# Variance matmuls over 128 columns, and one more warm-up matmul, in a modulated feed-forward kernel

## What was changed

The moving operand of a variance matmul is a view that reads the same two columns 64 times over, so it has 128 columns, and its PSUM output is 128 columns wide; only the first two are read afterwards. One matmul more is run behind the wait for the first half of W (4 in place of 3).

```diff
-WAKE = 22, 3
+WAKE = 22, 4
+WIDE = P
@@
         def var_bank(m):
-            return bank[KD * m][:, 0:B]
+            return bank[KD * m][:, 0:WIDE]
@@
-                act.activation(of_tile(root, m), var_bank(m), ACT.Sqrt, bias=eps[:]).then_inc(root_made, 1)
+                act.activation(of_tile(root, m), var_bank(m)[:, 0:B], ACT.Sqrt, bias=eps[:]).then_inc(root_made, 1)
@@
-                dve.tensor_scalar(of_tile(var, m), var_bank(m), EPS, None, ALU.add).then_inc(var_made, 1)
+                dve.tensor_scalar(of_tile(var, m), var_bank(m)[:, 0:B], EPS, None, ALU.add).then_inc(var_made, 1)
@@
                 pe.wait_ge(w2_made, kt + 1)
+                ys2_wide = ys2[:, None, kt * B:(kt + 1) * B].broadcast_to([P, WIDE // B, B])
                 for m in range(KD):
-                    mm = pe.matmul(var_bank(m), w2[:, kt, m * P:(m + 1) * P], ys2[:, kt * B:(kt + 1) * B],
+                    mm = pe.matmul(var_bank(m), w2[:, kt, m * P:(m + 1) * P], ys2_wide,
                                    start=(kt == 0), stop=(kt == KD - 1))
```

## The computation

```
ys  = cond / sqrt(256)                                  # cond: (16, 256)
d   = rsqrt(einsum('bi,io->bo', ys*ys, W*W) + 1e-8)     # the "variance", W: (256, 256)
h   = einsum('bsi,io->bso', x * ys[:, None, :], W) * d[:, None, :]   # x: (16, 256, 256)
h   = concat([h, -h], -1)
h   = relu(s0 * h @ sign(k0)) * 2                       # k0: (512, 1024) booleans, sign is +1 or -1
h   = relu(s1 * h @ sign(k1)) * 2                       # k1: (1024, 1024)
out = x + s2 * h @ sign(k2)                             # k2: (1024, 256)
```

## The kernel as it stood

| what | before |
|---|---|
| time, median of 3 runs | 61.8 us (61.55 to 61.81) |
| span of the profiled execution, slowest core (core 5) | 59.3 us |
| spans of cores 0 to 7 | 56.1, 57.2, 59.2, 58.8, 57.7, 59.3, 57.6, 59.3 us |
| TensorE busy with matmuls, core 5 | 55.5 us, 94% of the span |
| share of the chain that ended last: the layers (L352) | 71% |
| share of that chain: transfers of x | 9% |
| share of that chain: projections (L301) | 8% |
| granted TensorE clock, mean of a core | 0.992 to 1.000 |

### One profiled run, no edit

The page is one execution under the profiler, slowest core; times in us unless marked ns, Lnnn a source line. Parts: engine busy times, 40 slices in busy tenths (PEclk is TensorE's granted clock), DMA queues, the critical chain, the costliest instruction groups (busy, mean ns, idle before and its releaser), DMA issues.

```text
span 59.3 us, 672 instructions; the slowest of 8 cores (56.1 to 59.3 us)
## 1 busy us (share of the span) xinstructions
PE 55.5 (94%) x265; PEld 46.7 (79%) x265; DVE 20.2 (34%) x43; ACT 14.2 (24%) x26; POOL 14.3 (24%) x20
## 2 busy tenths in 40 slices
PE   4999999999999999999999999999999999999910
PEld 5968788897788888888888888888888888899900
DVE  0042259169999950401304022040310404042130
ACT  5422225334665700404012040210403004000000
POOL 1053000999999995000000000000000000000000
PEclk9999999999999999999999999999999999999999
DMA  0697999880000000000000000000000000003302
GB/s 0 171 64 140 272 329 221 249 311 15 0 0 11 0 0 0 0 0 0 0 0 0 0 0 0 0 0 0 0 0 11 0 0 0 0 0 130 126 10 88
DMA packets 2162, 3.18 MB, mean 54 GB/s; under 512 B 240, under 2 KB 1008, under 8 KB 2160
## 3 DMA queue, kind: packets, MB, share of 16 engines
q1 hardware_dynamic: 2160, 3.15, 20.0%
HBM read 2.63 MB, written 0.52 MB: 53 GB/s over the span
## 4 chain that ended last, share of the span: by engine, by line
PE 79%; DMA 9%; DVE 3%; SPq 2%; ACT 1%; issue 1%
PE bank L352 71%; DMA x_sb<-in_x_dram 9%; PE bank L301 8%; DVE wt L251 2%; SPq L140 1%; ACT h_hi L203 1%; DVE y_sb L288 1%; DVE h_lo L257 1%; SPq L141 1%
## 5 line engine op out<-in xcount | busy, mean ns | idle before, releaser
L352 PE MATMUL bank<-h_hi,wt 128*128 128x512 f32 (+1 forms) x100 | 23.8, 373 | 0.1
L352 PE MATMUL bank<-h_lo,wt 128*128 128x512 f32 (+1 forms) x100 | 23.7, 372 | 0.0
L352 PEld LDWEIGHTS bank<-h_hi,wt 128*128 128x128 f32 x100 | 17.8, 188 | 3.6 <-DVE wt L251 0.3
L352 PEld LDWEIGHTS bank<-h_lo,wt 128*128 128x128 f32 x100 | 17.8, 188 | 3.3
L276 DVE SCALAR_TENSOR_TENSOR h_lo<-bank,h_hi 128x512 fp32r<-128x512 f32 x8 | 5.5, 692 | 23.3 <-ACT h_hi L212 23.3
L176 POOL TENSOR_SCALAR wt<-k_sb,twice_sign,minus_sign 128x1024 fp32r<-128x1024 uint8 x8 | 10.8, 1363 | 5.5 <-DMA k_sb<-in_k_dram 5.5
L212 ACT ACTIVATE h_hi<-bank 128x512 fp32r<-128x512 f32 x8 | 4.8, 599 | 24.2 <-PE bank L352 24.2
L301 PE MATMUL bank<-x_sb,w_mod 128*128 128x256 f32 x16 | 6.9, 607 | 0.1
L301 PEld LDWEIGHTS bank<-x_sb,w_mod 128*128 128x128 f32 x16 | 4.8, 317 | 1.2 <-DMA x_sb<-in_x_dram 0.2
L209 ACT ACTIVATE h_hi<-bank 128x512 fp32r<-128x512 f32 x8 | 4.7, 598 | 3.2 <-PE bank L352 1.9
L272 DVE SCALAR_TENSOR_TENSOR h_lo<-bank,h_hi 128x512 fp32r<-128x512 f32 x8 | 4.9, 678 | 0.0
(11 more groups left out here) (27 smaller groups left out, 10.9 us busy)
## 6 DMA issues: line engine op xcount, KB each, us to landing
k_sb<-in_k_dram SPq DMA_DIRECT2D x7, 256.0 KB, 7.6
x_sb<-in_x_dram SPq DMA_DIRECT2D x2, 128.0 KB, 4.0
x_sb<-in_x_dram SPq DMA_DIRECT2D x1, 256.0 KB, 5.5
out_dram<-y_sb SPq DMA_DIRECT2D x1, 256.0 KB, 2.0
out_dram<-y_sb SPq DMA_DIRECT2D x2, 128.0 KB, 2.0
small_sb<-in_small_dram SPq DMA_DIRECT2D x1, 131.5 KB, 2.5
small_sb<-in_small_dram SPq DMA_DIRECT2D x1, 128.0 KB, 4.0
```

Source lines behind the costliest of these rows:

```text
L352: mm = pe.matmul(sums, weights[kt], h[part][:, kt, a:z], start=(part == 0 and kt == 0), stop=(part == 1 and kt == kts - 1))
```

## A guess before measuring

The prediction took TensorE to bound the end, with variance matmuls and projections ahead of 42 us of dense matmuls. From 61.8 us, 2.0 us saved on the twelve records and 0.3 us added gave 60.1 us, range 59.2 to 61.3.

## On the chip

New time over old: 0.967, so faster.

| what | before | changed |
|---|---|---|
| time, median | 61.79 us (61.55 to 61.81, 4 runs) | 59.71 us (59.04 to 60.76, 4 runs) |
| ratio | | 0.967, 95% interval 0.959 to 0.975 |
| slowest core's span, profiled execution | 59.3 us | 58.9 us |
| spans of cores 0 to 7, profiled execution | 56.1, 57.2, 59.2, 58.8, 57.7, 59.3, 57.6, 59.3 us | 58.9, 57.8, 56.4, 55.9, 57.4, 55.9, 56.1, 56.9 us |

The change is 3.3% faster. The profiled execution of the changed kernel is its slowest, at 60.76 us, so its span of 58.9 us says less of the gain than the table of times does; its cores one by one say more. Of the four executions two took 59.04 and 59.13 us, two 60.29 and 60.76 us; in each of these two a single core stood out, with a span of 58.5 and of 58.9 us. In every execution on record, of every kernel here, the time is the slowest core's span plus 1.75 to 1.86 us.

The account below looks back on a forecast made before the run.

Parts of the forecast that it names:

- a rise at 4 to 6 us: TensorE on slow cores: filling the stretch behind the warm-ups raises the rate then, shrinking the slowest core's twelve records by 2.0 us.
- the rivals: Experiments' other explanations: the extra warm-up matmul, only the data's landing, or the variance's width in itself; no chances given.
- The rate behind a granted clock of 1.00: Projection weight loads: 190 ns on core 0, median 337 ns on core 5, read as higher and lower rate.
- The price: TensorE ahead of the projections: one warm-up matmul, 0.11 us, and wider columns, at most 0.5 us, partly hidden.
- VectorE's fold of the first layer's weights: The fold behind h_lo, 0.97 us in the chain, may give back 0.2 us.
- the place where the twelve records start: Last twelve projection records on core 5 begin when x lands at 7.39 us; faster work ahead saves nothing more.
- the sum: Core 5's saving and cost applied to the kernel time: 61.8 - 2.0 + 0.3 = 60.1 us.
- a core that rises late: Projections on such a core keep part of the old time; no separate size given.
- any wider operand would do: Variance matmuls, 32-column test: any width above two makes all cores rise by 6 us, time 59.0 to 60.3 us; no chance.
- the width of the variance is the whole cause: Variance matmuls, constant-matmul tests: width itself matters, not streaming; 61.5 to 62.4 us, then 62.3 to 63.5 us; no chance.

## Looking back

### Why the prediction was right, and where a step of it was not

**The main cause.** The kernel is faster because its variance matmuls, which follow the warm-ups directly, now stream 128 columns instead of 2, and TensorE's rate therefore rises before or during the first projections on nearly all cores, where in the profiled execution before all but one rose only between about 8 and 12 us. With the wide columns alone the kernel took 59.62 us against 61.93 us (ratio 0.963, 0.955 to 0.972), with the whole change 59.71 us against 61.79 us. With the wide columns alone none of 32 core spans over four executions was above 58 us, where 63 of 104 were before. With the further warm-up matmul alone the kernel took 61.42 us against 61.93 us (ratio 0.999, 0.993 to 1.004), with 59 of 88 spans above 58 us: that half of the change does nothing that could be measured.

**The sign and the mechanism.** The prediction said that a rise at 4 to 6 us would shrink the last twelve projection records of the slowest core by 2.0 us. On that core they went from 4.85 to 2.82 us, with weight loads of 190 ns at the median instead of 337 ns. Before, one core of eight was through these records within 3.1 us, afterwards seven, and eight with the wide columns alone. That it is the streaming which counts, and not the width of the variance as such, is supported and not settled, as told under the rivals below.

The Trainium skill, "TensorE: Matmul & The Clock Gate", section "What's actually happening", says that the slow clock is the default and that activity lifts it. The trace agrees: in the kernel before, seven of the eight cores begin the projections with weight loads of 335 ns at the median, and the loads behind the rise take 190 ns.

**The rate behind a granted clock of 1.00.** The prediction read the rate from the durations, though the granted clock read 1.00 on the fast and on the slow core of the kernel before. The changed kernel bears that out: in a stretch where the granted clock read 0.50 the same weight loads took 337 ns, which is what the slowest core of the kernel before showed at the median while its clock read 1.00. The same page of the Trainium skill, section "Seeing it yourself", warns that the recorded clock events can be unreliable on this chip; here the row misses the state before the first rise.

**The price.** It was put at 0.3 us net, with 0.5 us as the bound for one widened pair and 0.11 us for the warm-up matmul. A widened pair cost 0.22 us at the low rate (1.20 against 0.98 us; by the start of the work behind it 0.99 against 0.85 us) and 0.10 us at the high one (0.71 against 0.61 us), less than half of the bound; that weight load hides the rest is argued and was not measured by itself. Of the 0.2 us that the prediction let VectorE's fold of the first layer's weights give back, about 0.1 us came: on the core that was slowest before, the end of the projections and the start of the dense part lie 1.9 us apart, 2.0 us before, and the fold is not in the chain any more.

**What failed: the place where the twelve records start.** The prediction let them start at 7.39 us, when x landed on the slowest core, and concluded that faster work ahead of them saves nothing. In the execution after, that core started them at 6.59 us, 0.85 us earlier than before, and its dense part 3.0 us earlier, where the sum had 2.0 us for the records; another core was the slowest. Elsewhere the wait was there as forecast: another core of that execution waited 0.83 us for x and started them at 7.80 us. When x and W land differs from execution to execution and from core to core, and the sum of one core's trace was no more than a typical case.

**What failed: a core that falls back.** The prediction counted a core that rises late, not one that rises and falls again. In the profiled execution of the changed kernel the slowest core had risen, idled 2.04 us for the second half of W, fell to a granted clock of 0.50, and took 4.05 us for the twelve records; its span was 58.9 us where the fastest cores had 55.9 us. With the warm-up matmul alone three cores rose early and fell back likewise. In the traces only cores that fell back have a mean granted clock below 0.98 (0.968 to 0.970). By that mark falling back was common before the change (21 of 104 core spans) and is rare with wide columns (1 of 64, with the whole change and the wide columns alone); whether the columns themselves prevent it was not tested. The one fall explains the execution of 60.76 us; that of 60.29 us left no trace. That 60.1 us forecast and 59.71 us measured lie so near is in part luck: the core in the sum gained more than it said, the slowest core lost part of that, and the median lies between executions near 59.1 us and executions above 60.2 us.

**What the rivals came to.** That any wider operand would do is not borne out: with 32 columns the kernel took 61.40 us (60.05 to 61.61), and only three cores were fast. That the width of the variance is the whole cause is not borne out either: with two columns and sixteen matmuls on constants behind the first variance matmuls one of five executions took 59.27 us, and over four of them, without the slowest of 65.87 us, 7 of 32 core spans were above 58 us, where 35 of 56 were before. But in the profiled execution only four cores rose before their first projections, three between 8 and 9 us and one later still, and the median was 62.11 us, so constant matmuls did not do what the wide columns do. How much of the gain the second, later pair of wide matmuls carries is open: with it narrow the kernel took 60.68 us (ratio 0.971, 0.966 to 0.977), with 4 of 32 core spans above 58 us.

### What to carry to other kernels

Look at what follows the warm-up matmuls: if the first real matmuls have a few columns each and are nearly all weight load, try to widen them (0.22 us a pair here) before adding warm-ups; one more warm-up gained nothing here. Read the rate from the durations of one kind of weight load, core by core, since the slowest core sets the time and one core that rises late or falls back can cost much of the gain (60.76 us against 59.04 us for the same kernel). Judge such a change by all cores of all executions: one profiled execution with the warm-up alone showed five early rises that the other executions did not bear out. Then look at the waits behind the rise: a core that idles for a transfer can lose it again.

### What the runs showed of the hardware that was not expected

A core that had risen was back at a granted clock of 0.50 after one idle stretch of 2.04 us, while another of the same execution kept 1.00 through a wait of 1.75 us. The length of the wait alone does not tell them apart: with two-column variance matmuls and the further warm-up, two cores were at 0.50 just behind waits of 1.52 and 1.63 us. And the granted clock's row reads 1.00 ahead of a core's first rise, where weight loads of 337 ns show the lower level.
